# One pass over a graph and mixture-of-experts kernel: the power issued ahead of the residual sum, regrouped matmuls, and another split of W2

### Which function is being tuned?

```python
# x, adj: (128, 128, 128) f32; 8 experts, D = 128, H = 512
def layernorm(x): m = mean(x, -1); v = mean((x - m)**2, -1); return (x - m) / sqrt(v + eps)

x = x + gnn(layernorm(x), adj)
x = x + ffn(layernorm(x))

def gnn(h, adj):
    d = power(sum(adj, -1), -0.5)                    # 0 where infinite
    norm_adj = adj * d[:, :, None] * d[:, None, :]
    return relu(norm_adj @ (h @ W.T + b))            # per graph

def ffn(x):                                          # 16384 tokens, LN_EPS = 1e-5
    logits = x @ Wr + br
    top_p, top_idx = top_k(softmax(logits), 2); weights = top_p / sum(top_p)
    xn = (x - mean(x)) * rsqrt(var(x) + LN_EPS)
    xe = xn * ln_g[e] + ln_b[e]
    h = gelu(xe @ W1[e] + b1[e]); y = h @ W2[e] + b2[e]
    return sum of the two chosen experts' y, by weights
```

### Which lines change?

- POOL's step: the power (`y`) is issued ahead of the residual sum (`x1`); both wait for what they waited for.
- PE's step: the groups come in the order adjacency transposes, GNN, XD, LOGITS, TURN; before it was TURN, transposes, LOGITS, GNN, XD. ScalarE's step copies `aggT` ahead of `x1T`.
- W2: the low halves came from two matmuls an expert (64 x W2 in f32 less the high half) and a ScalarE copy. Now ScalarE scales W2 in place by 64, and POOL subtracts the high half once its steps are done. `ident_w` and `minus_h` go. The banks of the W1 products are used in another order.
- ScalarE writes `iota_q` in six pieces between the experts' halves, and `graph_before` after the exponential.
- VectorE finds the top two of the first half of the tokens wholly in its last five steps, and the last two low halves of W1 are subtracted after the shares.

```diff
@@ -321,7 +319,7 @@
         SMALL = 8
         LEAN = 10
         W_LOAD, W_STEP = UNITS - 1, UNITS + 2
-        W1_BANK, W1_FREED = (0, 1, 2, 3, 0, 1, 2, 3), (0, 0, 0, 0, 1, 2, 3, 4)
+        W1_BANK, W1_FREED = (0, 1, 2, 3, 2, 3, 0, 1), (0, 0, 0, 0, 3, 4, 1, 2)
         CONSTS, SEEDS = 14, 3
         SLOT_BANK = (4, 5, 6, 7, 0, 1, 2, 3)
         block = ctx.enter_context(nc.Block())
@@ -471,12 +469,6 @@
                 pool.wait_ge(b2_ok, 2)
 
             def step(t):
-                if t.active[SUM]:
-                    u, m, r = t.unit(SUM)
-                    ge(pool, relu_ok, u + 1)
-                    ge(pool, rows_st[r], 16 * m)
-                    ge(pool, x1T_ps, u - RING_A + 1)
-                    pool.tensor_tensor(x1[:, r], x_in[:, r], relu[:, r % 2], ALU.add).then_inc(x1_ok, 1)
                 if t.active[STAT1] or t.active[STAT2]:
                     u, m, r = t.unit(0)
                     cols = slice(0 if t.active[STAT1] else 2 * GPU, 4 * GPU if t.active[STAT2] else 2 * GPU)
@@ -485,12 +477,23 @@
                     ge(pool, scale_ok, u - STAT2 - 1)
                     pool.tensor_tensor(y[:, r % 2, cols], z[:, r % 2, cols], neg_half[:, cols],
                                        ALU.pow).then_inc(y_ok, 1)
+                if t.active[SUM]:
+                    u, m, r = t.unit(SUM)
+                    ge(pool, relu_ok, u + 1)
+                    ge(pool, rows_st[r], 16 * m)
+                    ge(pool, x1T_ps, u - RING_A + 1)
+                    pool.tensor_tensor(x1[:, r], x_in[:, r], relu[:, r % 2], ALU.add).then_inc(x1_ok, 1)
                 if isinstance(t.i, int) and t.unit(0)[0] == 2:
                     high_biases()
                 if isinstance(t.i, int) and SEEDS <= t.unit(0)[0] < SEEDS + 4:
                     tables(t.unit(0)[0])
 
             steps(pool, RING_A, UNITS, STAT2, step)
+
+            for e in range(E):
+                pool.wait_ge(w2s_ok, e + 1)
+                pool.tensor_tensor(wts[:, e, W2L:W2L + H], w2_f[:, e, :], wts[:, e, W2H:W2H + H],
+                                   ALU.subtract).then_inc(w2l_ok, 1)
 
 
             made = [0]
@@ -573,8 +576,6 @@
                 for e in range(E):
                     last = act.activation(mix[:, e, :], lean[:, :], ACT.Copy, scale=lnT[:, e:e + 1])
                 last.then_inc(mix_ok, 1)
-                act.activation(minus_h[:, :], ident[:, :], ACT.Copy, scale=-1.0)
-                act.activation(ident_w[:, :], ident[:, :], ACT.Copy, scale=WSCALE)
                 act.wait_ge(mix_ok, 2)
                 act.activation(mix[:, :, P - 1], lnT[:, E:2 * E], ACT.Copy).then_inc(mix_ok, 1)
 
@@ -600,16 +601,16 @@
                         last = act.activation(relu[:, r % 2, c], bank[4 + r % 2][:, c * P:(c + 1) * P],
                                               ACT.Relu, scale=dinv[:, r, c:c + 1])
                     last.then_inc(relu_ok, 1)
+                if t.active[XD]:
+                    u, m, r = t.unit(XD)
+                    ge(act, agg_ps, u + 1)
+                    ge(act, gnn_ps, u - 1)
+                    act.activation(aggT[:, r % 2], bank[2][:, :], ACT.Copy).then_inc(agg_ok, 1)
                 if t.active[TURN]:
                     u, m, r = t.unit(TURN)
                     ge(act, x1T_ps, u + 1)
                     ge(act, lg_ps, u - 1)
                     act.activation(x1T[:, r % 2], bank[3][:, :], ACT.Copy).then_inc(x1T_ok, 1)
-                if t.active[XD]:
-                    u, m, r = t.unit(XD)
-                    ge(act, agg_ps, u + 1)
-                    ge(act, gnn_ps, u - 1)
-                    act.activation(aggT[:, r % 2], bank[2][:, :], ACT.Copy).then_inc(agg_ok, 1)
                 if isinstance(t.i, int) and t.unit(0)[0] == 2:
                     small_weights()
                 if isinstance(t.i, int) and t.unit(0)[0] >= W_STEP - 1:
@@ -621,25 +622,27 @@
                         act.wait_ge(w2_ld[(k + 1) // (E // 2)], 16)
                     act.activation(wts[:, k + 1, W2H:W2H + H], w2_f[:, k + 1, :], ACT.Copy,
                                    scale=WSCALE).then_inc(w2h_ok, 1)
+                    act.activation(w2_f[:, k + 1, :], w2_f[:, k + 1, :], ACT.Copy, scale=WSCALE).then_inc(w2s_ok, 1)
                 if 0 <= k - 1 < E:
                     act.wait_ge(mix_ps, k)
                     act.activation(wts[:, k - 1, W1H:W1H + H], bank[W1_BANK[k - 1]], ACT.Copy).then_inc(w1h_ok, 1)
-                    act.wait_ge(w2_ps, k)
-                    act.activation(wts[:, k - 1, W2L:W2L + H], bank[4 + (k - 1) % 2], ACT.Copy).then_inc(w2l_ok, 1)
 
             steps(act, RING_A, UNITS, TURN, step)
 
 
-            for k in range(UNITS + TURN - W_STEP, E):
+            act.wait_ge(consts, CONSTS)
+            first = UNITS + TURN - W_STEP
+            for k in range(first, E):
                 halves(k)
-            act.wait_ge(consts, CONSTS)
-            act.activation(iota_q[:, :, :], pair_no[:, :].unsqueeze(2).to_broadcast([P, PAIRS, B]),
-                           ACT.Copy).then_inc(wide_ok, 1)
-            act.activation(graph_before[:, :, :], later[:, :].unsqueeze(2).to_broadcast([P, B, PAIRS]),
-                           ACT.Copy).then_inc(wide_ok, 1)
+                some = slice((k - first) * PAIRS // (E - first), (k - first + 1) * PAIRS // (E - first))
+                last = act.activation(iota_q[:, some, :],
+                                      pair_no[:, some].unsqueeze(2).to_broadcast([P, some.stop - some.start, B]), ACT.Copy)
+            last.then_inc(wide_ok, 1)
             halves(E)
             act.wait_ge(gap_ok, 1)
             act.activation(sm["e"][:, :], sm["t1"][:, :], ACT.Exp).then_inc(exp_ok, 1)
+            act.activation(graph_before[:, :, :], later[:, :].unsqueeze(2).to_broadcast([P, B, PAIRS]),
+                           ACT.Copy).then_inc(wide_ok, 1)
             act.wait_ge(count_ps, 1)
             act.activation(counts[:, :], bank[3][:, SCOLS:SCOLS + PAIRS], ACT.Copy).then_inc(count_ok, 1)
 
@@ -692,13 +695,6 @@
             pe.matmul(bank[4][:, 2 * E:3 * E], centre[:, :], wr_in[:, :], start=True, stop=True).then_inc(prep_ps, 1)
 
             def step(t):
-                if t.active[TURN]:
-                    u, m, r = t.unit(TURN)
-                    ge(pe, x1_ok, u + 1)
-                    ge(pe, x1T_ok, u)
-                    for c in range(GPU):
-                        last = pe.transpose(bank[3][:, c * P:(c + 1) * P], x1[:, r, c], ident[:, :])
-                    last.then_inc(x1T_ps, 1)
                 if t.active[0]:
                     u, m, r = t.unit(0)
                     ge(pe, adj_ld[r], 16 * m + 16)
@@ -706,14 +702,6 @@
                     for c in range(GPU):
                         last = pe.transpose(bank[r % 2][:, c * P:(c + 1) * P], adj_in[:, r, c], ident[:, :])
                     last.then_inc(adjT_ps, 1)
-                if t.active[LOGITS]:
-                    u, m, r = t.unit(LOGITS)
-                    ge(pe, x1T_ok, u + 1)
-                    ge(pe, lg_ok, u - 1)
-                    for c in range(GPU):
-                        last = pe.matmul(bank[6 + r % 2][:, c * LW:(c + 1) * LW],
-                                         x1T[:, r % 2, c * P:(c + 1) * P], wr_sb[:, :], start=True, stop=True)
-                    last.then_inc(lg_ps, 1)
                 if t.active[GNN]:
                     u, m, r = t.unit(GNN)
                     ge(pe, prep_ok, 2)
@@ -733,6 +721,21 @@
                         last = pe.matmul(bank[2][:, c * P:(c + 1) * P], xd[:, r % 2, c],
                                          adjT[:, r % 3, c * P:(c + 1) * P], start=True, stop=True)
                     last.then_inc(agg_ps, 1)
+                if t.active[LOGITS]:
+                    u, m, r = t.unit(LOGITS)
+                    ge(pe, x1T_ok, u + 1)
+                    ge(pe, lg_ok, u - 1)
+                    for c in range(GPU):
+                        last = pe.matmul(bank[6 + r % 2][:, c * LW:(c + 1) * LW],
+                                         x1T[:, r % 2, c * P:(c + 1) * P], wr_sb[:, :], start=True, stop=True)
+                    last.then_inc(lg_ps, 1)
+                if t.active[TURN]:
+                    u, m, r = t.unit(TURN)
+                    ge(pe, x1_ok, u + 1)
+                    ge(pe, x1T_ok, u)
+                    for c in range(GPU):
+                        last = pe.transpose(bank[3][:, c * P:(c + 1) * P], x1[:, r, c], ident[:, :])
+                    last.then_inc(x1T_ps, 1)
                 if isinstance(t.i, int) and t.unit(0)[0] >= W_STEP:
                     products(t.unit(0)[0] - W_STEP)
 
@@ -751,13 +754,6 @@
                 ge(pe, w1l_ok, W1_FREED[e])
                 pe.matmul(bank[W1_BANK[e]], mix[:, e, :], w1_f[:, e, :], start=True, stop=False)
                 pe.matmul(bank[W1_BANK[e]], b1_row[:, e, :], b1_hl[:, :], start=False, stop=True).then_inc(mix_ps, 1)
-                pe.wait_ge(w2h_ok, e + 1)
-                if e < 2:
```

(24 more changed lines are left out.)

### What does the profiler show before the change?

How to read it: one execution, slowest core, us unless ns; L and a number is a source line. 1 busy time by engine, 2 the same in 40 slices (tenths; PEclk the granted TensorE clock), 3 DMA queues, 4 the chain that set the end, 5 groups by cost and what they waited for, 6 DMA issues and landing times.

```text
span 723.9 us, 24994 instructions
## 1 busy us (share of the span) xinstructions
PE 639.9 (88%) x9162; PEld 599.1 (83%) x9162; DVE 575.6 (80%) x1791; ACT 530.8 (73%) x947; POOL 476.5 (66%) x437
## 2 busy tenths in 40 slices
PE   3778777777946849999999999999999999999996
PEld 3667777776413639999999999999999999999996
DVE  5699999997679977777777777777777777777774
ACT  3787878887665937777777777777777777777773
POOL 8998888888110065676767777676767676676753
PEclk9899999999966579999999999999999999999999
DMA  4355555558209511111112111111111111112210
GB/s 152 96 166 152 158 149 156 153 152 245 61 1 12 5 39 36 47 48 47 47 46 51 44 48 45 46 45 47 49 45 47 47 48 44 49 47 48 36 18 1
DMA packets 55296, 50.13 MB, mean 69 GB/s; under 512 B 23824, under 2 KB 40358, under 8 KB 55190
## 3 DMA queue, kind: packets, MB, share of 16 engines
q1 hardware_dynamic: 44626, 29.63, 18.8%
q0 software_dynamic: 9920, 18.90, 11.1%
q10 hardware_dynamic: 644, 0.12, 0.1%
HBM read 31.57 MB, written 18.81 MB: 70 GB/s over the span
## 4 chain that ended last, share of the span: by engine, by line
PE 71%; DVE 11%; issue 7%; ACT 7%; POOL 2%; DMA 1%; DVEq 0%; POOLq 0%; ACTq 0%
PE banks L835 59%; PE banks L804 3%; PE banks L842 2%; DVE stats L913 2%; ACT xd L587 2%; DVE stats L895 2%; ACT relu L600 2%; PE banks L700 1%; ACT x1T L607 1%; DVE mv L919 1%; PE banks L758 1%; PE banks L714 1%; PE banks L752 1%; PE banks L769 1%; DMA gnn_b_col<-in_gnn_b 1%
## 5 line engine op out<-in xcount | busy, mean ns | idle before, releaser
L1181 DVE TENSOR_TENSOR hid_l<-banks,hid_h 128x1024 f16<-128x1024 f32 x155 | 189.9, 1225 | 93.8 <-ACT banks L679 93.8
L835 PE MATMUL banks<-xh,wts 128*128 128x128 f16 x2480 | 234.7, 220 | 2.7 <-DVE xl L1147 2.7
L677 ACT ACTIVATE hid_h<-banks 128x1024 f16<-128x1024 f32 x155 | 158.7, 1024 | 104.5 <-PE banks L835 104.5
L835 PE MATMUL banks<-wts,hid_h 128*128 x2480 | 233.0, 219 | 0.0
L835 PE MATMUL banks<-wts,hid_l 128*128 x1240 | 223.7, 219 | 0.0
L532 POOL DMA_INDIRECT out<-result,list_i x155 | 157.1, 1014 | 100.6 <-DVE result L1158 100.3
L835 PE MATMUL banks<-xl,wts 128*128 128x128 f16 x1240 | 217.2, 220 | 0.0
L524 POOL DMA_INDIRECT tile_row<-token_rows,list_i x155 | 160.3, 1034 | 83.7 <-issue 83.7
L835 PEld LDWEIGHTS banks<-xh,wts 128*128 x2480 | 198.1, 98 | 3.2 <-DVE xl L1147 3.2
L835 PEld LDWEIGHTS banks<-wts,hid_h 128*128 128x128 f16 x2480 | 190.7, 98 | 1.8
L679 ACT ACTIVATE banks<-banks 128x1024 f32<-128x1024 f32 x155 | 156.2, 1008 | 4.9
(11 more groups left out here) (198 smaller groups left out, 899.5 us busy)
## 6 DMA issues: line engine op xcount, KB each, us to landing
x_in<-in_x SPq DMA_DIRECT2D x32, 256.0 KB, 3.1
adj_in<-in_adj SPq DMA_DIRECT2D x32, 256.0 KB, 3.4
token_rows<-x SPq DMA_DIRECT2D x32, 256.0 KB, 3.3
tile_row<-token_rows,list_i POOLq DMA_INDIRECT x155, 2.7
out<-result,list_i POOLq DMA_INDIRECT x155, 2.3
w_f<-in_w SPq DMA_DIRECT2D x2, 1024.0 KB, 7.2
token_rows<-scales SPq DMA_DIRECT2D x1, 256.0 KB, 25.3
gnn_w_in<-in_gnn_w ACTq DMA_DIRECT2D x1, 64.0 KB, 3.1
```

Of the source, the lines that this page charges most:

```text
L677: act.activation(hid_h[:, u % 3], z, ACT.Gelu, scale=1.0 / WSCALE).then_inc(hh_ok, 1)
L835: last = pe.matmul(out, stationary, moving, start=start, stop=stop)
L1181: dve.tensor_tensor(hid_l[:, u % 3], z_u, hid_h[:, u % 3], ALU.subtract).then_inc(hl_ok, 1)
```

### How long did it take before?

| | |
|---|---|
| median of 3 runs | 726.94 us (725.79 to 727.55) |
| profiled execution | 725.62 us, span 723.9 us |
| busy over the span | PE 88%, DVE 80%, ACT 73%, POOL 66% |
| 60 to 100 us (stage one): busy of 40 us | PE 31.60, DVE 37.37, ACT 33.00, POOL 32.73 |
| 195 to 210 us (drain): busy of 15 us | PE 7.83, DVE 11.07, ACT 10.83, POOL 0.00 |
| granted TensorE clock | 1.00 at 60 to 195 us, 0.84 at 195 to 210, 0.59 at 210 to 250, 1.00 at 270 to 400 |

### Faster or slower?

The kernel now needs 11.4% more time.

The changed kernel takes 809.71 us (median, 808.06 to 810.47) against 726.65 us: ratio 1.114, 95% interval 1.1116 to 1.1164. Its profiled execution spans 806.3 us, 82.4 us more than before.

A forecast was written before the change was run, and what follows sets the result against it. The prediction took a ring of z, power, sum and statistics to bound the graph stage at 8.0 us a step: 727 + 82 (28 turns) + 3 (last four steps) - 5 (drain) = 807 us, range 790 to 828.

The forecast's parts named there:

- Ring over POOL: Graph stage: z, power, sum and next statistics follow in one circle, 8.0 us a step instead of 5.1.
- 28 turns of the loop: Graph stage, steps 4 to 31: each turn 2.9 us longer, 82 us more in all.
- The shorter steps at the end: Four steps behind the last load, power and VectorE's part about half as long: 3 us more.
- The clock: TensorE in the loop: a half-empty PE may get a lower clock, lengthening its part; range reaches further up, no size.
- The drain: After the loop: ScalarE's wide copies spread or moved, W2 products gone, POOL's subtractions beside other work: 5 us saved.
- The way to the other side: Graph stage: statistics not waiting behind the power spare ScalarE's nms wait, 0.94 us over 28 steps: about 696 us.

### Why was the prediction right in size and half right in cause?

The main cause of the loss: the change closes two rings across engines in the graph stage, each of which alone holds a step at 7 to 9 us where it was 5.1. One is closed by POOL's new order, one by PE's. The first alone, closed in the kernel before, costs 77.0 us of the 83.1 that the whole change loses.

- **Ring over POOL.** The prediction said that the power, once ahead of the sum, puts z, power, sum and statistics in one circle, 8.0 us a step. Shown: this exchange alone, made in the kernel before, took 803.44 us against 726.44. In the changed kernel the terms measure 3.52 us from the statistics to z's end, 2.88, 1.27 and hand-offs of 0.20: 7.87.
- **Ring over PE, which the prediction missed.** It held the POOL exchange for the whole of the loss and gave the regrouped PE no term but a lower clock; this is the step that failed. PE takes its groups in order, and the change put the logits of unit t-5 behind XD of unit t-1, the product of the scaled x (xd) and the adjacency. XD waits for ScalarE's xd, that for nms, a factor that VectorE makes last in its step, and VectorE's next step needs the logits near its start. Shown: with only the sum put ahead again, the changed kernel still took 794.52 us, and VectorE waited 108.7 us of 205 to read the logits; with that and the logits read one step later 718.02; with both orders put back 725.80.
- **Why the number came out all the same.** The rings run side by side, so their costs do not add. With both orders back as the base, 725.8 us, the regrouped PE alone costs 68.7 us and the power first alone 74.0, together 142.7; the changed kernel, with both, takes 809.7 us, 83.9 more than that base. A sum with one ring is near the sum with two, and undone one at a time the two parts seem to cost 15.2 and 9.9 us. That the missed ring left the number right is luck: it is about as long as the one that was foreseen, and runs beside it.
- **The step's size.** 28 turns of the loop were to cost 82 us more, at 8.0 us a step, and cost 84.7. That was too high for the POOL ring (7.84 a step on average, both where the exchange on POOL was made alone and where only PE's order was put back) and too low for what PE adds: putting only PE's order back took 9.9 us off the changed kernel, 7.3 of them in these 28 steps. They lie in the longest steps, up to 8.7 us, in which the logits come last: VectorE waited 10.1 us for its reads of them between 40 and 245 us, and 2.2 with PE's old order, where no step is over 8.3. The shorter steps at the end were put at 3 us more; the last three cost 1.8, and the start, which the sum left out, 1.7.
- **The clock.** The range was open above because an idler PE might be granted a lower clock. It was: 0.83 in the loop against 0.98. PE's XD group takes 1.16 us at the full clock of 2.4 GHz and up to 2.08 at stretches of 1.2 GHz. The Trainium skill, page "TensorE: Matmul & The Clock Gate", section "HAM oscillation — how this bites in real kernels", tells of loops whose waits bring the clock down each time round; the trace agrees in part: PE's weight loads waited 82.8 us of 205 for xd, and the clock fell, but 13 of the 26 XD groups that start between 39.8 and 245 us still took 1.16 us. With PE's old order back the clock is as low (0.82), and yet the kernel is 9.9 us faster: the low clock cost time where PE lay on a ring. In a step of 8.71 us XD and logits took 2.08 and 1.88 us and VectorE waited 0.99 us for the logits; in one of 7.86 us they took 1.16 and 1.04 us and it did not wait.
- **The drain.** Put at a gain of 5 us, it gained 6.8 (30.1 to 23.3 us from the last statistics to the one-hot), and the sorting behind it gave 1.1 back. The wide copies left the path; which part of the drain's changes earned how much was not tried.
- **The way to the other side** was put at 696 us: if the statistics did not have to wait behind the power, an early power was to spare ScalarE its wait for nms, 0.94 us a step. With statistics and logits both read a step later, the changed kernel took 722.31 us, not 696: ScalarE's wait fell to 5.7 us between 40 and 160 us, but VectorE waited 21.1 us for loads of x, and POOL 24.9 us for z. With the sum first and only the logits read a step later it fell to 4.9 us between 40 and 165 us (23.6 in the kernel before), and the 28 steps took 141.3 us against 142.2. So ScalarE's wait was not what set the step there: VectorE was busy for 119.5 of those 125 us (118.4 before), and while that work stays as it is, a shorter wait of ScalarE cannot take 0.94 us off a step.

### What carries over to other kernels?

In a software pipeline over in-order engines, check an exchange of two instructions by following every ring: from what the moved instruction waits for, through what now stands behind it, to whoever opens the next step with that result; if the ring is longer than the step, it is the new step. Do this for each engine whose order changes, since two rings of like length hide each other: here undoing one of them gave back 9.9 or 15.2 us, undoing both 83.9. Such a ring can also be opened by the reader: with the sum first, one pipeline stage more between PE's logits and their reader gave back 76.5 us.

### What did the runs show of the hardware?

In these traces a sum on POOL holds up a small operation of VectorE that is issued beside it. In the kernel before the sum that starts at 109.78 us ends at 111.08; of two like operations of VectorE issued beside it the first, which starts within 0.01 us of it, takes 0.15 us, the second 1.24 us, to the sum's end (in the changed kernel that one takes 0.16). In the step ahead it is an operation with one tensor as input that is held, beside a sum from 104.69 to 105.96 us:

```profile
104.71 1.27 DVE L931 TENSOR_SCALAR z<-mv 128x4 f32<-128x4 f32 x1
...
109.79 0.15 DVE L937 SCALAR_TENSOR_TENSOR mr<-mv,y 128x4 f32<-128x4 f32 x1
109.87 1.24 DVE L939 SCALAR_TENSOR_TENSOR dinv<-deg,y 128x4 f32<-128x4 f32 x1
```

In the changed kernel VectorE idles during the sum, and the same 783 instructions of the loop are busy for 110.88 us instead of 135.28: the engine looks 24 us lighter in a kernel that is 83 us slower. The Trainium skill, page "SBUF — State Buffer", section "Who interferes with whom", says that a VectorE instruction with two SBUF inputs contends with a GpSimd instruction that reads SBUF and that the later one blocks; the trace agrees for 13 of the 28 steps, 1.24 us being about the rest of the sum. In the other 15 what is held for 0.47 to 1.28 us is a TENSOR_SCALAR into z, with one tensor as input, which that sentence does not cover.
